# Scores and row maxima of a causal attention on 64-row halves of TensorE's array, with a product more and wider exponentials

**Profile.** The page is one execution under the profiler, slowest core; times in us unless marked ns, Lnnn a source line. Parts: engine busy times, 40 slices in busy tenths (PEclk is TensorE's granted clock), DMA queues, the critical chain, the costliest instruction groups (busy, mean ns, idle before and its releaser), DMA issues.

```text
span 928.9 us, 14194 instructions
## 1 busy us (share of the span) xinstructions
PE 869.9 (94%) x4394; PEld 538.3 (58%) x4394; DVE 534.3 (58%) x1570; ACT 500.8 (54%) x955; POOL 275.6 (30%) x414
## 2 busy tenths in 40 slices
PE   4879997988999999999999999999999999999995
PEld 2656654655556655566666565565656655565553
DVE  6432521365567677665768676766677758750213
ACT  3555455515556665645565565646556555546641
POOL 2200276604776454142624141031411000002001
PEclk9899999997999999999999999999999999999996
DMA  5000000000000000000000000000000000000000
GB/s 163 1 1 0 1 1 1 0 1 2 1 1 1 2 1 1 1 1 12 1 2 1 1 1 1 1 1 13 1 1 2 1 1 1 1 13 1 1 8 4
DMA packets 7928, 5.86 MB, mean 6 GB/s; under 512 B 1776, under 2 KB 6832, under 8 KB 7856
## 3 DMA queue, kind: packets, MB, share of 16 engines
q1 hardware_dynamic: 7856, 4.96, 1.8%
HBM read 3.77 MB, written 1.05 MB: 5 GB/s over the span
## 4 chain that ended last, share of the span: by engine, by line
PE 85%; ACT 4%; DVE 3%; issue 2%; POOL 2%; SPq 1%; DMA 1%; DVEq 0%; ACTq 0%; POOLq 0%
PE psum L542 15%; PE psum L560 14%; PE psum L573 14%; PE psum L562 13%; PE psum L495 6%; PE psum L419 5%; PE psum L607 4%; PE psum L621 3%; PE psum L522 2%; PE psum L533 2%; PE psum L639 2%; ACT region L705 2%; PE psum L641 2%; PE psum L640 2%; DVE region L947 1%
## 5 line engine op out<-in xcount | busy, mean ns | idle before, releaser
L741 ACT ACTIVATE region<-psum 128x512 f32<-128x512 f32 x544 | 318.0, 598 | 239.2 <-PE psum L562 227.4
L947 DVE TENSOR_REDUCE region<-psum 128x1 f32<-128x512 f32 (+3 forms) x576 | 333.0, 598 | 168.1 <-PE psum L542 164.5
L560 PE MATMUL psum<-qT,kT 97*128 97x512 f32 x544 | 248.6, 457 | 2.3 <-DMA qT<-neg_maxT 1.0
L542 PE MATMUL psum<-kT,qT 96*128 96x512 f32 (+3 forms) x640 | 233.3, 399 | 3.2 <-DVE region L947 1.8
L562 PE MATMUL psum<-qT,kT 96*128 96x512 f32 x544 | 216.5, 398 | 0.0
L542 PEld LDWEIGHTS psum<-kT,qT 96*128 96x128 f32 x640 | 121.8, 191 | 115.9 <-DVE region L947 48.5
L573 PE MATMUL psum<-region,val 128*32 128x512 f32 x1088 | 143.3, 609 | 0.7 <-ACT region L741 0.7
L560 PEld LDWEIGHTS psum<-qT,kT 97*128 97x128 f32 x544 | 103.5, 190 | 57.2 <-ACT region L741 30.7
L1124 POOL TENSOR_SCALAR_AFFINE_SELECT region<-region 128x512 f32<-128x512 f32 x64 | 40.0, 635 | 264.1 <-ACT region L741 263.4
L562 PEld LDWEIGHTS psum<-qT,kT 96*128 96x128 f32 x544 | 104.3, 192 | 20.3 <-issue 7.5
L895 DVE TENSOR_REDUCE hmax<-psum 128x1 f32<-128x1024 f32 x32 | 39.2, 1225 | 81.2 <-PE psum L641 79.4
(11 more groups left out here) (164 smaller groups left out, 882.9 us busy)
## 6 DMA issues: line engine op xcount, KB each, us to landing
X<-in_x SPq DMA_DIRECT2D x4, 256.0 KB, 4.3
out<-region SPq DMA_DIRECT2D x3, 256.0 KB, 2.3
wall<-in_w_all SPq DMA_DIRECT2D x1, 408.0 KB, 3.3
weg<-in_w_eg SPq DMA_DIRECT2D x1, 288.0 KB, 3.7
weu<-in_w_eu SPq DMA_DIRECT2D x1, 288.0 KB, 4.1
staging<-in_w_nope SPq DMA_DIRECT2D x1, 256.0 KB, 2.9
staging<-in_w_out SPq DMA_DIRECT2D x1, 256.0 KB, 3.2
wed<-in_w_ed SPq DMA_DIRECT2D x1, 256.0 KB, 4.1
```

The source lines that it names most:

```text
L542: last = nc.tensor.matmul(psum[:, MX_BANKS[m % MB], 0:k1 - k0], qT[0:2 * KD, i % 3, h * P:(h + 1) * P], kT[0:2 * KD, 0, k0:k1], start=True ...
L560: nc.tensor.matmul(psum[:, tile_bank(n), :], kT[0:2 * KD + 1, 0, j * P:(j + 1) * P], qT[0:2 * KD + 1, i % 3, cols], start=True, stop=False)
L741: nc.scalar.activation(pb[:, n % SLOTS, :], psum[:, tile_bank(n), :], ACT.Exp, scale=SCALE_B).then_inc(tile_exp, 1)
L947: last = nc.vector.tensor_reduce(part_max[:, i % 2, h, c:c + 1], scores[:, 0:diag], AX.X, ALU.max)
```

**Starting point.**

- median of 3 runs: 928.18 us (923.45 to 930.16)
- the profiled execution: its time, and its span beside it: 928.18 us is the median it stands beside, span 928.9 us, 14194 instructions
- TensorE products (PE) busy: 869.9 us, 94%
- VectorE (DVE) busy: 534.3 us, 58%
- ScalarE (ACT) busy: 500.8 us, 54%
- GpSimd (POOL) busy: 275.6 us, 30%
- chain that ended last, by engine: PE 85%, ACT 4%, DVE 3%
- chain, largest lines: L542 (maxima) 15%, L560 and L562 (scores) 14% and 13%, L573 (weighted sums) 14%
- first and last exponential of the second attention (L741): 207.1 and 902.7 us

**Computes.**

```python
q = concat([q_nope, rope(q_rope)], -1)          # 16 heads, 32 + 32
k = concat([kv, rope(k_rope)], -1)              # kv = kv_latent @ Wkvb; k_rope is shared by the heads
v = concat([kv, zeros_like(k_rope)], -1)
att = einsum('bhqd,bhkd->bhqk', q, k) / sqrt(64)
att = where(tril, att, -inf)
att = softmax(att, -1)
y = einsum('bhqk,bhkd->bhqd', att, v) @ Wo
```

**Change tried.** A head's key and query values (48, padded to 64 rows) now stand once on rows 0 to 63 and once on rows 64 to 127, one head of a pair on each half. The high and low parts are no longer stacked on rows: high and low parts of queries stand in two halves of `qT` (`qh`, `ql`), and a score is three products (high x high, high x low, low x high). The products of a pair go to two banks: a pair of `st` fills a bank pair out of two such pairs, and one exponential takes both; a pair of `mx` fills the only bank pair for maxima, and one reduction takes both. The small products have one bank instead of two. The split into high and low parts moves from GpSimd to ScalarE (rounding) and VectorE (difference), behind the transposes. The lags of the plan are counted in pairs.

```diff
-SLOTS = 16
-AV_LAG = 3
-Y_LAG = 2
+KW = 64
+PAIRS = H // 2
+SLOTS = 8
+AV_LAG = 2
+Y_LAG = 1
-X_LAG = 8
-ROW_LAG = 2
-NM_LEAD = 5
+X_LAG = 4
+ROW_LAG = 1
+NM_LEAD = 4
-ST_BANKS = (0, 1)
-MX_BANKS = (2, 4, 5)
+ST_BANKS = ((0, 1), (4, 5))
+MX_BANKS = (2, 3)
+ACC = 6
+MISC = 7
...
-        return [("mx", i, h, c) for h in range(H) for c in range(i // 4 + 1)]
+        return [("mx", i, m, c) for m in range(PAIRS) for c in range(i // 4 + 1)]
...
-        tiles = [(g, j) for j in key_blocks(i) for g in range(4)]
+        tiles = [(p, j) for j in key_blocks(i) for p in range(2)]
...
         def misc(T):
 
-            return psum[:, 7 if T < len(early) else 6 + (T - len(early)) % 2, :]
+            return psum[:, MISC, :]
 
         def turn_before(T):
 
-            E0 = len(early)
-            return T - 1 if 0 < T < E0 else T - 2 if T >= E0 + 2 else None
+            return T - 1 if T > 0 else None
...
@@ TensorE
                 elif kind == "mx":
-                    _, _, h, c = step
-                    m = max_no[step]
-                    if m >= MB:
-                        pe.wait_ge(max_emptied, m - MB + 1)
-                    wait_emptied(pe, turn["tq", i, h // HG])
+
+                    _, _, m, c = step
+                    if max_no[step] >= 1:
+                        pe.wait_ge(max_emptied, max_no[step])
+                    wait_emptied(pe, turn["tq", i, m // HG])
                     k0, k1, _ = chunk(i, c)
-                    last = nc.tensor.matmul(psum[:, MX_BANKS[m % MB], 0:k1 - k0], qT[0:2 * KD, i % 3, h * P:(h + 1) * P],
-                                            kT[0:2 * KD, 0, k0:k1], start=True, stop=True)
+                    for s in range(2):
+                        rows = slice(KW * s, KW * s + KD)
+                        last = nc.tensor.matmul(psum[:, MX_BANKS[s], 0:k1 - k0], qh[rows, i % 3, m * P:(m + 1) * P],
+                                                kT[rows, 0, k0:k1], start=True, stop=True)
                     last.then_inc(max_filled, 1)
...
-                    cols = slice(g * BANK, (g + 1) * BANK)
-                    nc.tensor.matmul(psum[:, tile_bank(n), :], kT[0:2 * KD + 1, 0, j * P:(j + 1) * P], qT[0:2 * KD + 1, i % 3, cols],
-                                     start=True, stop=False)
-                    nc.tensor.matmul(psum[:, tile_bank(n), :], kT[0:2 * KD, 1, j * P:(j + 1) * P], qT[0:2 * KD, i % 3, cols],
-                                     start=False, stop=True).then_inc(tile_filled, 1)
+                    keys, cols = slice(j * P, (j + 1) * P), slice(p * BANK, (p + 1) * BANK)
+
+                    for s in range(2):
+                        rows = slice(KW * s, KW * s + KD + 1)
+                        nc.tensor.matmul(psum[:, tile_banks(n)[s], :], kT[rows, 0, keys], qh[rows, i % 3, cols], start=True, stop=False)
+                    for s in range(2):
+                        rows = slice(KW * s, KW * s + KD)
+                        nc.tensor.matmul(psum[:, tile_banks(n)[s], :], kT[rows, 1, keys], qh[rows, i % 3, cols], start=False, stop=False)
+                    for s in range(2):
+                        rows = slice(KW * s, KW * s + KD)
+                        last = nc.tensor.matmul(psum[:, tile_banks(n)[s], :], kT[rows, 0, keys], ql[rows, i % 3, cols], start=False, stop=True)
+                    last.then_inc(tile_filled, 1)
...
@@ ScalarE
-                    nc.scalar.activation(pb[:, n % SLOTS, :], psum[:, tile_bank(n), :], ACT.Exp, scale=SCALE_B).then_inc(tile_exp, 1)
+                    nc.scalar.activation(pb[:, n % SLOTS, :, :], bank_pair(tile_banks(n))[:, :, :], ACT.Exp, scale=SCALE_B).then_inc(tile_exp, 1)
...
@@ VectorE
+            def low_parts(step):
...
+                    nc.vector.tensor_tensor(ql[:, i % 3, cols], misc(T)[:, :], qh[:, i % 3, cols].bitcast(F32), ALU.subtract).then_inc(dve_emptied, 1)
...
-                    scores = psum[:, MX_BANKS[m % MB], :]
+                    scores = bank_pair(MX_BANKS)
                     if diag > 0:
-                        last = nc.vector.tensor_reduce(part_max[:, i % 2, h, c:c + 1], scores[:, 0:diag], AX.X, ALU.max)
+                        last = nc.vector.tensor_reduce(part_max[:, i % 2, :, m, c], scores[:, :, 0:diag], AX.X, ALU.max)
                     if diag < k1 - k0:
...
+                        for s in range(2):
+                            last = nc.vector.tensor_tensor_reduce(out=masked[s][:], in0=scores[:, s, diag:k1 - k0], in1=fut[:], scale=1.0, scalar=-BIG,
+                                                                  op0=ALU.add, op1=ALU.max, accum_out=part_max[:, i % 2, s, m, spot:spot + 1])
```

More of the change, by code:

```diff
@@ L87, in stack @@
     def stack(i):
-        return [("tk", i)] + [("tq", i, g) for g in range(4)]
+        return [("tk", i)] + [("tq", i, p) for p in range(2)]
     def maxima(i):
-        return [("mx", i, h, c) for h in range(H) for c in range(i // 4 + 1)]
+        return [("mx", i, m, c) for m in range(PAIRS) for c in range(i // 4 + 1)]
     def experts(t):
@@ L108, in plan_layers @@
     for n in range(NB // 2):
-        plan += [("lf", n)] + first[2 * n:2 * n + 2]
+        plan += [("lf", n)] + first[n:n + 1]
     plan.append(("nr", 0))
     for n in range(NB // 2):
-        plan += [("lf", NB // 2 + n)] + second[2 * n:2 * n + 2]
+        plan += [("lf", NB // 2 + n)] + second[n:n + 1]
         if n == 1:
@@ L125, in plan_layers @@
         if i < 2:
-            maxi = maxima(2)[:H // 2] if i == 0 else maxima(2)[H // 2:]
+            maxi = maxima(2)[:PAIRS // 2] if i == 0 else maxima(2)[PAIRS // 2:]
         prep = (stack(i + 2) if 1 <= i < NB - 2 else []) + (project(i + 3) if 1 <= i < NB - 3 else [])
@@ L132, in plan_layers @@
             t, start = starts.index(i) - 1, slot + AV_LAG + 4 * Y_LAG + X_LAG
-            end = slot + 4 * sum(range(i + 1, i + 1 + EXPERT_BLOCKS[t + 1][1])) - 4
+            end = slot + 2 * sum(range(i + 1, i + 1 + EXPERT_BLOCKS[t + 1][1])) - 2
             steps = experts(t)
             side = [(start + (end - start) * n // len(steps), step) for n, step in enumerate(steps)]
-        for n, (g, j) in enumerate(tiles):
+        for n, (p, j) in enumerate(tiles):
             if slot > 0:
-                plan.append(("st", i, g, j))
-            if g == 3:
-                wait = AV_LAG + (4 if j == i and i > 0 else 0)
+                plan.append(("st", i, p, j))
+            if p == 1:
+                wait = AV_LAG + (2 if j == i and i > 0 else 0)
                 late.append((slot + wait, len(late), ("av", i, j)))
@@ L166, in plan_layers @@
         turns += step[0] in EMPTIES
-        if gate and (turns == 2 or step == ("eu",) + gate):
+        if gate and turns == 1:
             spaced.append(("gc",) + gate)
@@ L191, in build @@
             emptied.append((who, tally[who]))
+        if step[0] in ("tk", "tq"):
+            rounded_no[step] = len(rounded_no)
         elif step[0] == "mx":
@@ L285, in build @@
         val = sb("val", [P, NB, VW])
[L286 to L289, removed]
+        pb = take(SLOTS * 2 * BANK).rearrange("p (n s c) -> p n s c", n=SLOTS, s=2)
+        kd = sb("kd", [P, 2, KW])
+        part_max = take(2 * H * 5).rearrange("p (a s m c) -> p a s m c", a=2, s=2, m=PAIRS)
         masked = [mean_b, gi]
@@ L494, in local_field @@
                 for m in range(m0, m1):
-                    last = nc.tensor.matmul(psum[:, 6 if t < NG - 1 else 3, :], s_tok[:, m, :], probT[:, t % 2, m, :],
+                    last = nc.tensor.matmul(psum[:, ACC, :], s_tok[:, m, :], probT[:, t % 2, m, :],
                                             start=(m == 0), stop=(m == NB - 1))
@@ L548, in follow @@
                 elif kind == "st":
[L549 to L552, removed]
+                    _, _, p, j = step
+                    n = tile_no[i, p, j]
+                    if p == 0 and j == i:
+                        pe.wait_ge(max_row_in, 32 * (i + 1))
                     if n - last_tiles >= LB:
@@ L692, in absorb @@
                 act.wait_ge(absorb_filled, 2)
-                nc.scalar.copy(wall[:, 1:H + 1, 0:LAT], psum[:, 6, 0:H * LAT].rearrange("p (h r) -> p h r", h=H)).then_inc(absorb_ready, 1)
+                for p in range(2):
+                    last = nc.scalar.copy(wall[:, 1 + 8 * p:9 + 8 * p, 0:LAT].rearrange("p (m s) r -> p s m r", s=2),
+                                          psum[:, 6, p * 8 * LAT:(p + 1) * 8 * LAT].rearrange("p (s m r) -> p s m r", s=2, m=HG))
+                last.then_inc(absorb_ready, 1)
                 nc.scalar.copy(wvo[:], psum[:, 6, BANK // 2:BANK].rearrange("p (k c) -> p k c", k=2)).then_inc(absorb_ready, 1)
@@ L722, in follow @@
                     h0, h1 = HALVES[step[2]]
-                    if i >= 1:
-                        act.wait_ge(q_high, 4 * (i - 1) + 2 * step[2] + 2)
-                    nc.scalar.copy(raw[:, h0:h1, :], misc(T)[:, 0:(h1 - h0) * KD].rearrange("p (h d) -> p h d", d=KD)).then_inc(act_emptied, 1)
+                    if i >= 2:
```

(55 more changed lines are left out.)

106 lines of the change are left out of this document (49 added, 57 removed).

**Forecast.** Bound: a serial TensorE-VectorE exchange. 608 us of turns, 110 of slots without maxima, about 215 ahead, 30 of last experts and 20 of VectorE's work made about 980 us; range 905 to 1060 us, 8 times in 10.

**Effect.** Slower: a run takes 26.7% more time than it did.

| | before | after |
|---|---|---|
| median | 927.44 us (923.45 to 930.16, 4 runs) | 1179.92 us (1166.62 to 1185.95, 4 runs) |
| ratio of after to before | | 1.267 (95% interval 1.259 to 1.275) |
| mean granted TensorE clock of the profiled execution | 0.977 | 0.806 |
| first and last exponential of the second attention | 207.1 and 902.7 us | 201.7 and 1147.0 us |

The kernel is 27% slower. The profiled execution took 1181.7 us, its span is 1180.0 us. Some executions of a kernel run longer at a lower granted clock; the ratios leave out those over 1.5% above the fastest, the medians do not. Nearly all of the loss lies in the second attention: its exponentials begin 5 us earlier and end 244 us later.

The account below looks back on a forecast made before the run.

Parts of the forecast that it names:

- a serial exchange between TensorE and VectorE: Second attention: the next two products of maxima wait until VectorE has read the only pair of banks; this becomes the bound.
- The turn: Row maxima, second attention: products to VectorE start 0.53 us, reduction of two banks 1.23, release 0.1, together 1.85 us.
- The 2.0 us a turn: Row maxima, second attention: the 1.85 us turn taken as 2.0 us; 304 turns after the first two blocks, 608 us.
- two 64-row halves run together: Scores and maxima of the second attention: products on the two row halves were expected to overlap on TensorE.
- some 115 us of scores and maxima: TensorE, second attention: work shed if halves overlap, about 272 x 0.2 us of scores and 304 x 0.2 us of maxima.
- slots without maxima: Second attention: score steps without maxima, 13 x 4 and 32 at about 1.3 us each, 110 us in all.
- 20 us of VectorE's work between turns: Second attention: VectorE's other work standing in the chain between turns of the maxima, 20 us of the sum.
- the misfits: Second attention: scores, weighted sums and the small products' single bank do not always fit inside a turn; 2.0 for 1.85 us.
- everything fits inside the handoff: Second attention: shorter handoff, turn of 1.65 us, about 875 us; no chance of its own, faster by over 1% had 0.17.
- the halves do not overlap: Scores and maxima of the second attention: 64-row products would not run together, nearer 1,080 us; no chance of its own.
- they cost by themselves: Scores and maxima: 64-row products cost or lower the clock; raised for the follow-up runs, not in the prediction, no chance given.

**Why the prediction was wrong.**

**The main cause.** Most of the 253 us that the changed kernel is slower come from its row maxima having one pair of banks: the next two products wait until VectorE has reduced both banks, one turn takes 1.83 us at full clock, TensorE idles in it, and its clock falls. With the reduction cut from 1.23 to 0.29 us, its masked pieces left out, and every product and every wait of TensorE kept, the kernel took 956.66 us in place of 1179.92; with a second pair of banks for the maxima, taken from the scores, it took 1033.28 us; and the kernel before with nothing but its maxima handed over in pairs took 1110.71 us in place of about 925.

**Right.** That the bound moves from TensorE's issue to a serial exchange between TensorE and VectorE. The turn was put at 1.85 us (0.53 us to VectorE's start, 1.23 us of reduction, 0.1 us of release, an estimate); the one read from the trace of after has 0.55, 1.23 and 0.05 us, and the median time between starts of successive pairs of maxima, worked out from the trace where the clock stood at its upper level at both, is 1.83 us (167 cases). The 2.0 us a turn that entered the sum held too: of the 308 such times in the second attention, at either clock, 256 are under 3.5 us, and these take 2.01 us on average. That two 64-row halves run together: pairs stand 0.23 to 0.24 us apart. The Trainium skill says so in "TensorE: Matmul & The Clock Gate", Part 3 on packing small matmuls: products on different row groups run concurrently; the trace agrees. TensorE was to shed some 115 us of scores and maxima; an account of its time in the trace, with each product counted at 2.4 GHz, gives 57 us of scores and 56 us of maxima (232 to 175 and 113 to 57).

**Wrong: the size, 980 us for 1179.92.** The steps that failed are the terms for what stands outside the turns. The other 52 of the 308 times between maxima, which hold the slots without maxima (a slot is one step of scores) and half of the small products, take 356 us; the sum had some 190 us for them (52 turns of 2.0 us, 52 slots without maxima at 1.3 us, 20 us of VectorE's work between turns). The last block, which has no maxima, takes 80 us from the last maxima to the last weighted sum, for 42 us in the sum. Together these two make the 200 us that are missing. By the account, 90 of the 356 us are the lower clock and 63 us gaps ahead of small products.

The main reason that the runs show is that every term was taken at the full clock: the sum names no clock and has nothing for what an idle TensorE does to it. The mean granted clock of the profile before was 0.977. The records of after show the lower level for 459 us of the span (44 before). The slot of 1.3 us was right at the upper level, where four slots in a row took 5.30 us; the same products took 9.61 us, 2.4 us a slot, at the lower level; the median turn is 2.3 us where it starts and ends at the lower level (77 cases). By the account the lower clock takes 146 us more than before in the whole second attention. That size is read from the trace and not isolated: filling the waits with products showed the direction only (clock from 0.81 to about 0.9 and over, time 1151.73 us with some 130 us of work added on the halves, 1198.46 us with as much over all rows).

The Trainium skill describes this in "TensorE: Matmul & The Clock Gate", Part 1: the clock is gated by activity, and the lower level is the one that idleness leaves. The trace agrees: the records have the two levels only, and the first fall in the second attention is at 204 us, where TensorE had waited 1.2 us for VectorE between short products.

**Too small: the misfits.** 0.15 us a turn, and no term of its own, were put down for the steps that do not fit into a turn and for the single bank of the small products. The gaps ahead of small products alone grew from 36 to 109 us, and with the reduction cut to 0.29 us 100 of them remained. Nor had the sum a term for changes of array layout between half-array pairs and small products over all rows: at the upper level TensorE stood still for 0.22 us (median) on the way to a small product and 0.10 us on the way back, for 0.02 us and nothing before. Gaps of over 0.3 us make 56 of the 109 us. No run gave the small products a second bank, so how much is the bank and how much the layout stays open.

**The rivals.** That everything fits inside the handoff and the kernel becomes faster did not come true, even with the handoff cut short (956.66 us, 3% slower than before). That the halves do not overlap is ruled out by the spacing of their pairs. That they cost by themselves: without the third product the kernel took 1156.61 us, 23 us less for a third of the scores' work, and with the reduction cut to 0.29 us they ran at the upper clock from 400 us on. Their changes of layout beside the small products do cost, as said above, and no run isolates how much.

**What to carry to other kernels.**

Packing products side by side doubles the banks that one step holds. Count the banks before the columns: the Trainium skill names this in "TensorEngine Tiling (Array Packing)", Gotcha 1, PSUM pressure, and here the saving of 113 us on TensorE was paid with the buffering of an exchange whose shortening alone (the reduction at 0.29 us) gave back 223 us. Where one pair must stay single, leave it to the consumer with the shorter turn: with the scores on the single pair (1.02 us for an exponential) the kernel took 1033.28 us, with the maxima on it (1.23 us for a reduction) 1179.92 us.

When a change makes TensorE wait, price what is left at the lower clock too: terms taken from a profile at 0.98 need not hold once TensorE is less busy than in it.

**What the runs showed of the hardware.**

A busy share at the lower clock is inflated, since the same product lasts longer (0.80 for 0.50 us), so it must not be read as proof that TensorE was well fed. The kernel before with its maxima in pairs had TensorE busy 86% of the span at a clock of 0.948, the changed kernel with its maxima bank by bank 88% at 0.825; counted at 2.4 GHz, the products' own parts were some 64% and 53% of the second attention.

A change of array layout has a small price: from the last half-array pair to the weighted sums on four column groups the start came 0.32 to 0.33 us after the pair's (705.07 to 705.39 us after), for 0.23 to 0.24 us between products of one layout. At the upper level none of 73 such starts after the change, and none of 109 before it (from a product over nearly all rows), came sooner than 0.31 us. "TensorEngine Tiling (Array Packing)" in the Trainium skill, Key Properties, says that a change of tiling mode drains the engine; the trace agrees as to the price, some 0.09 us for this one, and does not show what the time goes to.
